# A mixture-of-experts layer: the seventh expert's output rows through a scratch array of one row per token

### Which function is being tuned?

```python
top_logits, top_idx = jax.lax.top_k(xf @ w_g.T, 2)
router_probs = jax.nn.softmax(top_logits, axis=-1)
# rank: the place of a token in its expert's buffer, valid if rank < capacity
buf = zeros((E, capacity, C)).at[top_idx, rank_c].add(contrib)
h = einsum('ecd,edf->ecf', buf, c_fc)
h = square(relu(h))
expert_out = einsum('ecf,efd->ecd', h, c_proj)
gathered = expert_out[top_idx, rank_c]
out = sum(gathered * probs_masked[..., None], axis=1)
x = x + out
```

### What was edited?

Expert 6 (the seventh) no longer writes to `chosen` but to a new array `next_late` with one row per token, which is zeroed in four more transfers. The read of `chosen` waits for the experts 0 to 5 alone. The read of `next_late` is issued behind it once expert 6's scatters are complete, and ahead of the read of `late`. VectorE computes the token numbers of both experts' rows and makes four more adds.

```diff
+    next_late = nc.dram_tensor("next_late", (N, C), mybir.dt.float32, kind="Internal").ap()
+    next_late_rows = next_late.rearrange("(p n) c -> p n c", p=P)
...
+        next_picked = sb("next_picked", [P, SEQS * TT, C])
-        late_token = sb("late_token", [P, ST], i32)
+        late_token = sb("late_token", [P, 2, ST], i32)
...
+            for n in range(0, SEQS * TT, 4):
+                sp.dma_start(next_late_rows[:, n:n + 4, :], zero_rows[:, 0:4, :]).then_inc(S["cleared"], 16)
...
             sp.wait_ge(spread_out[1], LAST // 2 * ST * 16)
-            sp.wait_ge(spread_out[0], EXPERTS // 2 * ST * 16)
+            sp.wait_ge(spread_out[0], LAST // 2 * ST * 16)
             W = SEQS * TT // MIX
             for i in range(MIX):
                 sp.dma_start(picked[:, i * W:(i + 1) * W, :, :], chosen_rows[:, i * W:(i + 1) * W, :, :]).then_inc(mix_in[i], 16)
+            sp.wait_ge(S["next_out"], ST * 16)
+            for i in range(MIX):
+                sp.dma_start(next_picked[:, i * W:(i + 1) * W, :], next_late_rows[:, i * W:(i + 1) * W, :]).then_inc(next_in[i], 16)
             sp.wait_ge(S["late_out"], ST * 16)
...
-            pool.wait_ge(S["cleared"], (SEQS * TT // 2 - 1 + SEQS * TT // 4) * 16)
+            pool.wait_ge(S["cleared"], (SEQS * TT // 2 - 1 + SEQS * TT // 4 * 2) * 16)
...
-            def scatter_last(b, j):
-
-                pool.wait_ge(S["y_out"], LAST * ST + j + 1)
+            def scatter_late(e, b, j, to, landed):
+
+                if j == 0:
+                    pool.wait_ge(S["late_named"], e - LAST + 2)
+                pool.wait_ge(S["y_out"], e * ST + j + 1)
                 nc.gpsimd.indirect_dma_start(
-                    out=late, out_offset=bass.IndirectOffsetOnAxis(ap=late_token[:, j:j + 1].bitcast(u32), axis=0),
+                    out=to, out_offset=bass.IndirectOffsetOnAxis(ap=late_token[:, b, j:j + 1].bitcast(u32), axis=0),
                     in_=y[:, b, j, :], in_offset=None, bounds_check=N - 1,
-                    oob_is_err=False).then_inc(S["late_out"], 16)
-
-            for e in range(LAST):
+                    oob_is_err=False).then_inc(landed, 16)
+
+            for e in range(LAST - 1):
                 for j in range(ST):
                     scatter(e, e % 2, j)
-            pool.wait_ge(S["late_named"], 1)
             for j in range(ST):
-                scatter_last(LAST % 2, j)
+                scatter_late(LAST - 1, (LAST - 1) % 2, j, next_late, S["next_out"])
+            for j in range(ST):
+                scatter_late(LAST, LAST % 2, j, late, S["late_out"])
...
             for i in range(MIX):
                 part = slice(i * W, (i + 1) * W)
+                dve.wait_ge(next_in[i], 16)
+                dve.wait_ge(S["mixed_early"], i + 1)
+                nc.vector.tensor_tensor(x1[:, part, :], x1[:, part, :], next_picked[:, part, :], ALU.add).then_inc(S["mixed_next"], 1)
+            for i in range(MIX):
+                part = slice(i * W, (i + 1) * W)
                 dve.wait_ge(late_in[i], 16)
-                dve.wait_ge(S["mixed_early"], i + 1)
+                dve.wait_ge(S["mixed_next"], i + 1)
                 nc.vector.tensor_tensor(x1[:, part, :], x1[:, part, :], late_picked[:, part, :], ALU.add).then_inc(S["mixed"], 1)
```

More of the change, by code:

```diff
@@ L166, in preln_gla_moe @@
             "xe0 xe1 w1_0 w1_1 w2_0 w2_1 xeT_ps xhi_ready xlo_ready w1hi_ready w1lo_ready h_ps relu_done hsq_done ye_ps y_out spread0 spread1 tagged cleared "
-            "mix_in0 mix_in1 mix_in2 mix_in3 late_in0 late_in1 late_in2 late_in3 pair_sum mixed_early late_named late_out mixed stored"
+            "mix_in0 mix_in1 mix_in2 mix_in3 late_in0 late_in1 late_in2 late_in3 pair_sum mixed_early next_in0 next_in1 next_in2 next_in3 mixed_next next_out late_named late_out mixed stored"
         ).split():
@@ L172, in preln_gla_moe @@
         spread_out = [S["spread0"], S["spread1"]]
+        next_in = [S[f"next_in{i}"] for i in range(MIX)]
         mix_in, late_in = [S[f"mix_in{i}"] for i in range(MIX)], [S[f"late_in{i}"] for i in range(MIX)]
@@ L934, in tag, with name_late @@
                 nc.vector.tensor_copy(tags[:, b, :, :].bitcast(i32), xe[:, b, :, C:ROW].bitcast(i32)).then_inc(S["tagged"], 1)
-            def name_last(b):
-                dve.wait_ge(S["tagged"], LAST + 1)
-                nc.vector.tensor_scalar(late_token[:, :], tags[:, b, :, 1].bitcast(i32), 1, None,
+            def name_late(e, b):
+                dve.wait_ge(S["tagged"], e + 1)
+                nc.vector.tensor_scalar(late_token[:, b, :], tags[:, b, :, 1].bitcast(i32), 1, None,
                                         ALU.logical_shift_right).then_inc(S["late_named"], 1)
@@ L950, in step @@
             def step(s, b, o):
-                if isinstance(s, int) and s == LAST:
-                    name_last(b)
+                if isinstance(s, int) and s in (LAST - 1, LAST):
+                    name_late(s, b)
                 if within(s, EXPERTS):
```

### What does the profiler show before the change?

One profiled execution on the slowest core, in us unless ns is written; L12 is line 12 of the kernel. 1 busy time (PEld: TensorE's weight loads), 2 busy tenths in 40 slices (PEclk: granted clock), 3 DMA queues, 4 the chain that ended last, 5 costly groups with the idle time before them and its releaser, 6 DMA issues.

```text
span 232.6 us, 4168 instructions
## 1 busy us (share of the span) xinstructions
PE 184.4 (79%) x1127; PEld 159.0 (68%) x1127; DVE 165.4 (71%) x530; ACT 120.0 (52%) x313; POOL 126.3 (54%) x138
## 2 busy tenths in 40 slices
PE   7749999987979889885843967999999999997100
PEld 5438886866668667664633857999899899996100
DVE  4499998998989989898762204675775865854463
ACT  4668698968694968663246004734624526411000
POOL 8205472649688695958566510064555645756700
PEclk9988999999999999997995697999999999999955
DMA  3899990001010000001011033051642624210867
GB/s 103 270 262 179 221 372 17 0 4 37 11 34 11 23 23 11 23 16 34 11 39 53 26 96 112 35 161 44 180 111 81 195 56 145 75 34 31 297 236 231
DMA packets 26129, 22.68 MB, mean 98 GB/s; under 512 B 2464, under 2 KB 21552, under 8 KB 26112
## 3 DMA queue, kind: packets, MB, share of 16 engines
q1 hardware_dynamic: 23712, 17.99, 28.9%
q0 software_dynamic: 2400, 4.50, 5.7%
HBM read 11.39 MB, written 11.61 MB: 99 GB/s over the span
## 4 chain that ended last, share of the span: by engine, by line
PE 30%; issue 19%; DVE 16%; DMA 16%; POOL 7%; ACT 6%; SPq 2%; POOLq 1%; DVEq 0%; ACTq 0%
PE bank L1204 11%; PE wide L1192 9%; DMA xe<-slots 9%; DVE state L735 4%; POOL slots L350 3%; PE wide L1071 3%; DMA xall<-L_attn_x 2%; PE bank L1179 2%; DVE wide L724 2%; DMA late<-y,late_token 2%; DMA late_picked<-late 2%; POOL qs L323 1%; DMA slots<-rows,slot 1%; POOL r_silu L333 1%; SPq L229 1%
## 5 line engine op out<-in xcount | busy, mean ns | idle before, releaser
L378 POOL DMA_INDIRECT chosen<-y,tags x35 | 36.1, 1030 | 42.0 <-DVE y L948 36.2
L323 POOL TENSOR_TENSOR qs<-state,qT 128x512 f32<-128x512 f32 x32 | 41.0, 1282 | 27.0 <-DVE state L735 26.6
L1071 PE MATMUL wide<-qs,pick 128*128 128x256 f32 x128 | 35.6, 402 | 8.4 <-POOL qs L323 8.2
L350 POOL DMA_INDIRECT slots<-rows,slot x32 | 31.8, 992 | 15.7 <-issue 12.8
L735 DVE TENSOR_TENSOR_SCAN state<-decay,wide 128x512 f32<-128x512 f32 x32 | 38.7, 1210 | 0.8 <-ACT decay L455 0.7
L1204 PE MATMUL bank<-w,h 128*128 128x128 f32 x320 | 37.1, 275 | 1.7 <-issue 1.7
L1204 PEld LDWEIGHTS bank<-w,h 128*128 128x128 f32 x320 | 36.6, 192 | 1.9 <-issue 1.9
L1071 PEld LDWEIGHTS wide<-qs,pick 128*128 128x128 f32 x128 | 23.0, 193 | 17.4 <-POOL qs L323 10.4
L926 DVE TENSOR_TENSOR h<-h_relu 128x640 f32<-128x640 f32 x32 | 26.4, 826 | 5.2 <-ACT h_relu L618 4.8
L618 ACT ACTIVATE h_relu<-wide 128x640 f32<-128x640 f32 x32 | 22.3, 706 | 12.0 <-PE wide L1192 9.6
L948 DVE TENSOR_SCALAR y<-bank,tags 128x128 f32<-128x128 f32 x40 | 13.4, 347 | 19.5 <-PE bank L1204 19.5
(11 more groups left out here) (147 smaller groups left out, 376.0 us busy)
## 6 DMA issues: line engine op xcount, KB each, us to landing
slots<-empty_rows SPq DMA_DIRECT2D x8, 325.0 KB, 9.8
xe<-slots SPq DMA_DIRECT2D x8, 325.0 KB, 3.3
w<-L_ffn_c_fc SPq DMA_DIRECT2D x8, 256.0 KB, 3.7
w<-L_ffn_c_proj SPq DMA_DIRECT2D x8, 256.0 KB, 3.7
picked<-chosen SPq DMA_DIRECT2D x4, 512.0 KB, 5.4
chosen<-zero_rows SPq DMA_DIRECT2D x7, 256.0 KB, 7.0
late<-zero_rows SPq DMA_DIRECT2D x4, 256.0 KB, 7.4
late_picked<-late SPq DMA_DIRECT2D x4, 256.0 KB, 3.5
```

What stands on the lines that cost most here:

```text
L323: nc.gpsimd.tensor_tensor(qs[:, j % 2, :].rearrange("p (e t) -> p e t", e=2), state[:, j % 2, :].rearrange("p (e t) -> p e t", e=2), qT[:, ...
L350: nc.gpsimd.indirect_dma_start(out=slots, out_offset=bass.IndirectOffsetOnAxis(ap=slot[:, b, t, c:c + 1].bitcast(u32), axis=0), in_=rows[: ...
L378: nc.gpsimd.indirect_dma_start(out=chosen, out_offset=bass.IndirectOffsetOnAxis(ap=tags[:, b, j, 1:2].bitcast(u32), axis=0), in_=y[:, b, j ...
L1071: last = nc.tensor.matmul(OT[b][:, 0:T], pick[:, 2 * j + i, :, :], qs[:, j % 2, i * T:(i + 1) * T], start=(j == 0 and i == 0), stop=(j == ...
```

### What were the times without the change?

| what | value |
|---|---|
| time, median of 3 runs | 233.57 us (231.57 to 234.07) |
| time of the profiled execution | 234.75 us |
| its span | 232.6 us |
| busy: PE, DVE, ACT, POOL | 79%, 71%, 52%, 54% of the span |
| last chain: PE, issue, DVE, DMA, POOL | 30%, 19%, 16%, 16%, 7% |
| `picked<-chosen`, 4 transfers of 512 KB | 5.4 us to landing (median) |
| `late_picked<-late`, 4 transfers of 256 KB | 3.5 us to landing (median) |

### What did the forecast say?

The prediction took the last expert's last scatter, then the read of `late`, adds and stores, to end the path. A gain of 1.2 to 1.7 us, partly given back by VectorE, left -0.8 to -1.4: 232.4 us, 230.6 to 234.3.

### What happened to the run time?

The kernel now needs 0.96% less time.

| | before | change |
|---|---|---|
| median of 21 runs each | 233.57 us | 231.18 us |
| range | 231.18 to 235.37 us | 228.92 to 232.33 us |
| time of the profiled execution | 234.75 us | 231.17 us |
| its span | 232.6 us | 229.3 us |

The ratio is 0.9904, 95% interval 0.9881 to 0.9927: the change takes off 2.4 us, just under 1%. The forecast was 232.4 us within 230.6 to 234.3.

A forecast was written before the change was run, and what follows sets the result against it.

The forecast's parts named there:

- The last scatter ends the path: Closing sequence: with the big read moved to about 205, the last scatter lands in 2.5 to 3 us, before 4.14.
- The first quarter of the last expert's rows: Read of `late`, begun near 222: its first quarter takes 3.5 to 3.9 us, there at 225.3 to 225.7.
- VectorE gives part of it back: Final adds: twelve of 0.69 us last to 225.0 to 225.2, four more to 228.1 to 228.6, against 229.42 before.
- The stores take 3 us, as before.: Very end: after the last add the stores take 3 us, unchanged.
- The extra zeroing hides.: Zeroing of 1 MB more, behind 26.4 to 28.0: hides from 35 to 45, where its DMA share is 0.02.
- The way to a slower kernel: Last two scatters and seventh expert's: lose 3 us in all, giving 235.2 us; slower by over 1% has chance 0.13.
- The sum, -0.8 to -1.4 us.: Whole kernel: net gain after VectorE's give-back is 0.8 to 1.4 us, with 232.4 us predicted.

### Why was the prediction right, and where it was too small?

The main cause of the 2.4 us, and of about 1.7 of them as far as the traces show, is that the read of the two-row array, 2 MB, no longer shares the DMA engines with the last expert's scatters, whose last landing starts the closing sequence of read, adds and stores. In the profiled executions that scatter landed 4.14 us after its issue before and 2.29 us after it in the change. Two runs show the cause from both sides: with the read put back among the last expert's scatters, and all else of the change kept (so that 3 MB of reads and not 2 are in flight beside them), it landed after 5.74 us and the gain was gone (235.31 us, ratio 1.0035); with the read and its adds left out of the kernel before, it landed after 2.24 us and the ratio was 0.9898, like the change's 0.9904. That it is the read and not VectorE's adds is shown by the change, which keeps the adds beside its last scatters. A smaller part is GpSimd's own instruction for the last scatter: 1.37 us before and 1.02 in the change, 0.35 of the 1.85 us. With more filler matmuls ahead of the experts, and the read where it was, that instruction took 0.97 us and the scatter still landed after 3.88.

The Trainium skill's page "DMA: Bandwidth & Descriptors", section "Queues, rings and completion order", has each DMA engine take turns between the queues that have work for it, a packet at a time; a scatter's pieces would then wait behind those of the read. The traces agree in direction: 4.14 us at a DMA share of 0.85 from issue to landing, 2.29 us at 0.32. The same page, section "Latency and other measured facts", also gives memory a latency that rises under load; no run here tells the two apart.

Point by point:

- *The last scatter ends the path, and lands sooner once the big read is gone from beside it; 1.2 to 1.7 us off.* Right in kind. The landing alone gave 1.85 us, as it took 2.29 us (2.70 in a second trace) and not 2.5 to 3. The read moved further than to about 205, to 202.88.
- *The first quarter of the last expert's rows takes 3.5 to 3.9 us to come and is there at 225.3 to 225.7.* This misreads the kernel before, whose quarters took 3.0 to 3.9 us: the first add of these rows began at 226.24, 3.03 us after the read's issue at 223.21. With 3.0 us the quarter would have been forecast for 224.6 to 225.1. In the change it took 3.17.
- *VectorE gives part of it back, because sixteen adds follow its last scaling in place of twelve: ready for the last four only at 225.0 to 225.2.* This is the step that failed. By the forecast's own times VectorE was ready ahead of the rows (225.3 to 225.7), so what it took back in the sum was in truth the late first quarter. The twelve adds took 7.81 us, one every 0.65, where 0.69 was reckoned: each lasts 0.68 to 0.69 us, but the four new ones, which do not wait for one another, started 0.60 apart. They ended at 222.62, 10.46 us behind the last expert's first scatter; on the clock of the kernel before that is 224.4. The rows of the last expert came 0.23 us later still. The run without the new read and adds had the same end, 17.08 us against 17.14. So nothing was given back; on the contrary, the last four adds no longer waited for their quarters one by one and took 2.65 us where they had spanned 3.18.
- *The stores take 3 us, as before.* From the last add to the end it was 3.80 us and not 3.18: 0.6 us came back here. The adds now end closer together, and a store took 3.3 us to land (median) where it had taken 2.8. In the four traces in which the last four adds follow each other without a wait this piece took 3.53 to 3.80 us, in the four with waits between them 3.03 to 3.39; that the four stores crowd each other is likely, and no run tested it alone.
- *The extra zeroing hides.* Right within the noise: alone it gave a ratio of 0.9996 (0.9957 to 1.0036).
- *The way to a slower kernel: adds back to back hold up GpSimd's scatters, by 3 us in all.* It did not come. The two scatters beside the continuous adds took 1.08 and 1.02 us, less than the 1.37 us of the one that met an add before. The Trainium skill, "SBUF — State Buffer", section "SBUF: two separate sides", calls the port pair shared by VectorE and GpSimd an exclusive lock: an operation of VectorE with two SBUF inputs, as these adds are, and a GpSimd operation that reads SBUF block each other until the first is done. The measurement decides: a scatter begun amid adds back to back took only 0.05 to 0.11 us over its usual 0.97, though each add lasts 0.69.
- *The sum, -0.8 to -1.4 us.* Too small, by the first quarter's time, which was booked as VectorE's, and by the landing; the stores took part of that back. The forecast's own terms give -0.8 to -1.3. The end gained 1.51 us in the first pair of traces. From the last expert's first scatter to the end it took 18.65, 19.36 and 18.92 us in the three kernels built on before that keep its read, a mean of 18.98, and 17.14 and 17.50 in the change, a mean of 17.32: 1.66 us, or 0.7%.

That leaves some 0.7 us of the measured 2.4 (interval 1.7 to 2.8) without a shown cause. The trace of the change was 1.79 us ahead before the end began, mostly because TensorE kept 2.4 GHz from 142 to 146 us (granted clock 1.00), where in the trace of before it fell to 1.2 (0.50 from 142 to 145). No run ties that to the change: the clock also stayed up in a kernel that has before's instructions up to there, and also fell in one that has the change's. A kernel that kept it up by more filler matmuls was not measurably faster (0.9974, 0.993 to 1.0018). The mean granted clock of whole executions does not settle it. It was 0.938 in the 21 runs of the change and 0.935 in its repetition, against 0.931 and 0.929 in the two sets of runs of before. An end shorter by 1.66 us at a clock near 0.5 accounts for about 0.003 of that (an estimate), and runs of one kernel differ by 0.02 and more. Whether the average execution of the change is ahead there by a few tenths stays open. The 0.7 us lie within what the interval and the scatter of the end from trace to trace allow.

### What carries over to other kernels?

When small scatters end the critical path, look at what else the DMA engines carry while these fly. A large read of data that is ready earlier can cost more beside them than ahead of them: here it cost 1.7 us at the end, and an extra array, a second read and four extra adds were cheap against it. What must be moved is the time in which its bytes are in flight. So split the data by who finishes last, and put each part's read into the time in which the engines still compute. And before counting two traces against each other, find the point up to which they agree: more than half of the difference of these two spans (1.8 of 3.3 us) arose far ahead of the stretch on which the change acts, and no run ties it to the change.

### What did the runs show of the hardware?

- Five scatters of 128 rows issued about 1.3 us apart landed in a median of 2.2 us without a read beside them, 3.1 to 3.5 beside a 1 MB read, 5.2 to 5.4 beside a 2 MB read and 5.7 beside 3 MB. The last of the five took 2.24 to 2.30, 2.29 to 2.70, 3.88 to 4.46 and 5.74 us.
- TensorE idles ahead of the first expert, until its rows have arrived, and that gap differs from one execution to the next. In the traces its clock fell to 1.2 GHz in the first expert after gaps of 2.35, 2.19 and 1.88 us and stayed at 2.4 after 1.57, 1.56, 1.46 and 1.09.
- An add of 128x512 float32 on VectorE lasts 0.68 to 0.69 us. One that waits for the result of the add before it started 0.72 us after that one, one that does not wait 0.60 to 0.65 us after it.
